# First attention: maximum pass with two buffers of two banks, exponent pass with two buffers of one bank

**Trace summary.** One profiled execution on the slowest core, in us unless ns is written; L12 is line 12 of the kernel. 1 busy time (PEld: TensorE's weight loads), 2 busy tenths in 40 slices (PEclk: granted clock), 3 DMA queues, 4 the chain that ended last, 5 costly groups with the idle time before them and its releaser, 6 DMA issues. The chain is left out here.

```text
span 1423.5 us, 24447 instructions
## 1 busy us (share of the span) xinstructions
PE 1189.8 (84%) x7410; PEld 599.0 (42%) x7410; DVE 1138.8 (80%) x3621; ACT 876.3 (62%) x1244; POOL 649.1 (46%) x802
## 2 busy tenths in 40 slices
PE   2878898898887859899999998849888888889864
PEld 0112222222222347677787777512333333333343
DVE  4768888888888887899999998956776666767667
ACT  1157677777776766688888887504555455555642
POOL 2412433443422684455565557733445355342345
PEclk9989999999999769999999999956999999999977
DMA  4232112112110001111111111111111111110001
GB/s 136 75 135 64 38 36 63 41 33 69 44 26 2 2 2 52 34 51 44 44 48 48 44 44 38 44 49 35 46 30 25 48 33 31 37 38 14 3 8 52
DMA packets 59379, 60.67 MB, mean 43 GB/s; under 512 B 12280, under 2 KB 49784, under 8 KB 59000
## 3 DMA queue, kind: packets, MB, share of 16 engines
q1 hardware_dynamic: 59272, 59.37, 14.9%
HBM read 46.34 MB, written 12.45 MB: 41 GB/s over the span
## 5 line engine op out<-in xcount | busy, mean ns | idle before, releaser
L517 ACT ACTIVATE arena<-PB 128x1024 f32<-128x1024 f32 (+3 forms) x512 | 441.3, 864 | 316.2 <-PE PB L434 180.3
L452 PE MATMUL PA<-ops 48*128 48x512 bf16 (+3 forms) x1024 | 329.3, 371 | 78.3 <-DVE MX L617 41.1
L617 DVE TENSOR_REDUCE MX<-PA 128x1 f32<-128x512 f32 x512 | 329.4, 680 | 78.1 <-PE PA L452 76.2
L612 DVE CUSTOM_DVE_ANT_0 W<-PA,W 128x256 f32<-128x256 f32 (+3 forms) x512 | 235.9, 485 | 123.8 <-issue 122.6
L428 PE MATMUL PB<-ops 50*128 50x512 bf16 (+3 forms) x1024 | 304.5, 363 | 23.9 <-DMA ops<-MT 22.8
L452 PEld LDWEIGHTS PA<-ops 48*128 48x128 bf16 x1024 | 82.9, 94 | 400.2 <-DVE MX L617 207.5
L414 PE MATMUL PV<-arena,VO 128*32 128x512 f32 (+3 forms) x2048 | 246.6, 555 | 5.4 <-ACT arena L517 5.3
L1064 DVE TENSOR_TENSOR HL<-arena,HH 128x512 fp32r<-128x512 f32 x256 | 231.5, 937 | 1.3 <-ACT HH L1268 1.2
L1264 ACT ACTIVATE arena<-PB,W 128x512 f32<-128x512 f32 x256 | 177.1, 692 | 74.2 <-DVE HL L1064 44.4
L1268 ACT ACTIVATE HH<-PB,W 128x512 fp32r<-128x512 f32 x256 | 177.2, 692 | 0.0
L543 POOL TENSOR_TENSOR MS<-zero,MX 128x16 bf16<-128x16 f32 x64 | 13.7, 214 | 339.7 <-DVE MX L617 203.9
(11 more groups left out here) (163 smaller groups left out, 1810.5 us busy)
## 6 DMA issues: line engine op xcount, KB each, us to landing
G<-gates SPq DMA_DIRECT2D x64, 256.0 KB, 3.3
scratch_q<-SPL SPq DMA_DIRECT2D x48, 128.0 KB, 2.3
ops<-scratch_q SPq DMA_DIRECT2D x128, 48.0 KB
ops<-scratch_q SPq DMA_DIRECT2D x128, 32.0 KB
ops<-MT SPq DMA_DIRECT2D x256, 2.0 KB
W<-w_dram SPq DMA_DIRECT2D x2, 2048.0 KB, 10.5
scratch_k<-SPL SPq DMA_DIRECT2D x24, 128.0 KB, 2.3
ops<-scratch_k SPq DMA_DIRECT2D x64, 48.0 KB
```

Of the source, the lines that this page charges most:

```text
L452: m = pe.matmul(PA[j % 2][:, 0:keys(i)], QO[r, bi % 2, h // 2, i * 128:(i + 1) * 128], KO[r, bi % 2, keys_at(h), 0:keys(i)], start=True, s ...
L517: nc.scalar.activation(P[:, u % 4, 2 * half:2 * half + 2, q0(t):T], PB[half][:, :].rearrange("p (j s) -> p j s", j=2)[:, :, q0(t):T], ACT. ...
L612: ins = nc.vector.tensor_tensor_reduce(out=MASKED[:, j % 2, 0:keys(i)], in0=PA[j % 2][:, 0:keys(i)], in1=mask_w[:, T - keys(i):T], scale=1 ...
L617: ins = nc.vector.tensor_reduce(mx, PA[j % 2][:, 0:keys(i)], AX.X, ALU.max)
```

**Starting point.**

- median of 3 runs: 1433.46 us (1430.16 to 1436.06)
- profiled execution: 1425.3 us, span 1423.5 us
- TensorE matmul: 1189.8 us busy, 84%
- VectorE: 1138.8 us, 80%
- ScalarE: 876.3 us, 62%
- GpSimd: 649.1 us, 46%
- granted TensorE clock, mean: 0.926

**Computes.**

```python
q = (jnp.einsum('btk,ok->bto', x, Wq) / scale).reshape(b, t, H, hd)
kk = (jnp.einsum('btk,ok->bto', x, Wk) / scale).reshape(b, t, H, hd)
v = jnp.einsum('btk,ok->bto', x, Wv).reshape(b, t, H, hd)
dot = jnp.einsum('bthd,bshd->bhts', q, kk)
att = jax.nn.softmax(dot, axis=-1)
out = jnp.einsum('bhts,bshd->bthd', att, v).reshape(b, t, k)
return jnp.einsum('btk,ok->bto', out, Wu) + bu
```

**Patch.** The six banks of PA and PB become one PSUM tensor, cut anew for the attention without a mask: banks 0 to 3 are two maximum buffers of two banks, banks 4 and 5 two exponent buffers of one bank. A maximum instruction reduces two heads and releases both. An exponent instruction does one head and is signalled by itself, so four of them make a unit. TensorE waits for the first head of a maximum pair only, and for each exponent bank by itself. The order of the matmuls is the same. The causal attention and the other parts see the banks where they were.

```diff
@@ -201,8 +201,14 @@
         XOT = sb("XOT", [128, T])
         Y = sb("Y", [128, NT, D])
 
-        PA = [psum("PA0", [128, 512]), psum("PA1", [128, 512])]
-        PB = [psum("PB0", [128, 1024]), psum("PB1", [128, 1024])]
+        PS = psum("PS", [128, 6 * 512])
+
+        def banks(first, n):
+            return PS[:, first * 512:(first + n) * 512]
+        PA = [banks(0, 1), banks(1, 1)]
+        PB = [banks(2, 2), banks(4, 2)]
+        PAIR_A = [banks(0, 2), banks(2, 2)]
+        ONE_B = [banks(4, 1), banks(5, 1)]
         PV = psum("PV", [128, 512])
         PM = psum("PM", [128, 512])
         PMb = PM[:, :].bitcast(BF16)
@@ -332,6 +338,7 @@
             kg = HG // share
             KROWS = kv_heads * HD
             QK_DMAS, M_DMAS = 4 * SPLITS, 2 * MAX_PARTS
+            EXPS = 2 if causal else HG
             keys_at = (lambda h: h // share) if share > 1 else (lambda h: h // 2)
 
             def keys(i):
@@ -406,7 +413,7 @@
                 def values(b, bi, u):
 
                     g, t = divmod(u, NT)
-                    pe.wait_ge(S["p_ready"], (b * UNITS + u + 1) * 2)
+                    pe.wait_ge(S["p_ready"], (b * UNITS + u + 1) * EXPS)
                     if t == 0 and not (isinstance(b, int) and b == 0 and g == 0):
                         pe.wait_ge(S["ot_ready"], b * NG + g)
                     for j in range(HG):
@@ -418,14 +425,20 @@
                 def score_t(b, bi, u, half, j):
 
                     g, t = divmod(u, NT)
-                    n = b * UNITS * 2 + u * 2 + half
                     h = g * HG + half * 2 + j
+                    first = isinstance(b, int) and b == 0 and u == 0
                     if half == 0 and j == 1 and t == 0:
                         pe.wait_ge(m_loaded[g], (b + 1) * 16 * M_DMAS)
-                    if j == 1 and not (isinstance(b, int) and b == 0 and u == 0):
-                        pe.wait_ge(S["p_ready"], n - 1)
+                    if causal:
+                        if j == 1 and not first:
+                            pe.wait_ge(S["p_ready"], b * UNITS * 2 + u * 2 + half - 1)
+                        bank = PB[half][:, j * 512:(j + 1) * 512]
+                    else:
+                        if not (first and half == 0):
+                            pe.wait_ge(S["p_ready"], (b * UNITS + u) * HG + half * 2 - j)
+                        bank = ONE_B[j]
                     r = rows_of(h % 2, 0, ROWS)
-                    m = pe.matmul(PB[half][:, j * 512 + q0(t):j * 512 + T],
+                    m = pe.matmul(bank[:, q0(t):T],
                                   KO[r, bi % 2, keys_at(h), t * 128:(t + 1) * 128], QO[r, bi % 2, h // 2, q0(t):T],
                                   start=True, stop=not causal)
                     if causal and j == 0:
@@ -433,7 +446,7 @@
                             at = k * 512 + q0(t)
                             m = pe.matmul(PB[half][:, at:at + 128], mask_b[:, :], ident_b[:, :],
                                           start=False, stop=True)
-                    if j == 0:
+                    if j == 0 or not causal:
                         m.then_inc(S["b_full"], 1)
 
                 def score(b, bi, u, j):
@@ -446,10 +459,17 @@
                         pe.wait_ge(filled, fills)
                     if j == 0 and t == 0:
                         pe.wait_ge(qk_loaded[g], (b + 1) * 16 * QK_DMAS)
-                    if not (isinstance(b, int) and b == 0 and u == 0 and j < 2):
-                        pe.wait_ge(S["a_free"], n - 1)
+                    first = isinstance(b, int) and b == 0 and u == 0
+                    if causal:
+                        if not (first and j < 2):
+                            pe.wait_ge(S["a_free"], n - 1)
+                        bank = PA[j % 2]
+                    else:
+                        if j % 2 == 0 and not first:
+                            pe.wait_ge(S["a_free"], n - 2)
+                        bank = PAIR_A[j // 2][:, j % 2 * 512:(j % 2 + 1) * 512]
                     r = rows_of(h % 2, 0, TERM_ROWS)
-                    m = pe.matmul(PA[j % 2][:, 0:keys(i)], QO[r, bi % 2, h // 2, i * 128:(i + 1) * 128],
+                    m = pe.matmul(bank[:, 0:keys(i)], QO[r, bi % 2, h // 2, i * 128:(i + 1) * 128],
                                   KO[r, bi % 2, keys_at(h), 0:keys(i)], start=True, stop=True)
                     m.then_inc(S["a_full"], 1)
 
@@ -510,14 +530,19 @@
                     g, t = divmod(u, NT)
                     for half in (0, 1):
                         if "attend" in st:
-                            n = b * UNITS * 2 + u * 2 + half
-                            act.wait_ge(S["b_full"], n + 1)
                             if half == 0 and not (isinstance(b, int) and b == 0 and u < 4):
                                 act.wait_ge(S["pv_done"], b * UNITS + u - 3)
-                            nc.scalar.activation(
-                                P[:, u % 4, 2 * half:2 * half + 2, q0(t):T],
-                                PB[half][:, :].rearrange("p (j s) -> p j s", j=2)[:, :, q0(t):T],
-                                ACT.Exp).then_inc(S["p_ready"], 1)
+                            if causal:
+                                act.wait_ge(S["b_full"], b * UNITS * 2 + u * 2 + half + 1)
+                                nc.scalar.activation(
+                                    P[:, u % 4, 2 * half:2 * half + 2, q0(t):T],
+                                    PB[half].rearrange("p (j s) -> p j s", j=2)[:, :, q0(t):T],
+                                    ACT.Exp).then_inc(S["p_ready"], 1)
+                            else:
+                                for j in (1, 0):
+                                    act.wait_ge(S["b_full"], (b * UNITS + u) * HG + half * 2 + 2 - j)
+                                    nc.scalar.activation(P[:, u % 4, 2 * half + j, :], ONE_B[j],
+                                                         ACT.Exp).then_inc(S["p_ready"], 1)
 
                         if half == 0 and "attend" in st and t == 0 and g > 0:
                             first = isinstance(b, int) and b == 0 and g == 1
@@ -604,17 +629,22 @@
                 def maximum(b, bi, u, j):
                     g, t = divmod(u, NT)
                     i = NT - 1 - t
+                    at = j % 2 * 2 + j // 2
+                    if not causal:
+                        if j % 2:
+                            v.wait_ge(S["a_full"], b * UNITS * NT + u * NT + j + 1)
+                            nc.vector.tensor_reduce(
+                                MX[:, bi % 2, g, i, :].rearrange("p (r k) -> p r k", r=2)[:, :, j // 2],
+                                PAIR_A[j // 2].rearrange("p (r s) -> p r s", r=2), AX.X, ALU.max
+                            ).then_inc(S["a_free"], 2)
+                        return
                     v.wait_ge(S["a_full"], b * UNITS * NT + u * NT + j + 1)
-                    at = j % 2 * 2 + j // 2
                     mx = MX[:, bi % 2, g, i, at:at + 1]
-                    if causal:
-                        nc.vector.memset(carry[:, j % 2:j % 2 + 1], 0.0)
-                        ins = nc.vector.tensor_tensor_reduce(
-                            out=MASKED[:, j % 2, 0:keys(i)], in0=PA[j % 2][:, 0:keys(i)],
-                            in1=mask_w[:, T - keys(i):T], scale=1.0, scalar=-3e38, op0=ALU.add, op1=ALU.max,
-                            accum_out=mx)
-                    else:
-                        ins = nc.vector.tensor_reduce(mx, PA[j % 2][:, 0:keys(i)], AX.X, ALU.max)
+                    nc.vector.memset(carry[:, j % 2:j % 2 + 1], 0.0)
+                    ins = nc.vector.tensor_tensor_reduce(
+                        out=MASKED[:, j % 2, 0:keys(i)], in0=PA[j % 2][:, 0:keys(i)],
+                        in1=mask_w[:, T - keys(i):T], scale=1.0, scalar=-3e38, op0=ALU.add, op1=ALU.max,
+                        accum_out=mx)
                     ins.then_inc(S["a_free"], 1)
 
                 def project(b, bi, u, i):
@@ -713,7 +743,7 @@
                     sp.wait_ge(S["q_scratch"], (b + 3) * 16 * SPLITS)
                     sp.wait_ge(S["k_scratch"], (b + 3) * 16 * SPLITS)
                     if "attend" in stages(bi):
-                        sp.wait_ge(S["b_full"], (b * UNITS + (g + 1) * NT) * 2)
+                        sp.wait_ge(S["b_full"], (b * UNITS + (g + 1) * NT) * EXPS)
                     sk, sq = scratch["k"][bi % 2], scratch["q"][bi % 2]
                     n = SPLITS * HD
                     if share == 1:
```

**Effect.** Run time went down by 0.89%.

The changed kernel took 1421.39 us (median of 5 runs, 1417.21 to 1423.51) against 1433.46 us (1430.16 to 1436.06): the ratio is 0.9911, with a 95% interval from 0.9884 to 0.9937, 12 us faster. Its profiled execution took 1421.4 us (span 1419.6 us) against 1425.3 us. That execution of the kernel before lies 8 us under its median, so the two traces can show about 4 of the 12 us.

The account below looks back on a forecast made before the run. It took the loop of TensorE's scores and VectorE's two banks to bound the first attention, 3.2 us a unit. Saving 13 us in full units and about 1 us in scoring units gave 1419, likeliest 1420 us, range 1399 to 1443.

Parts of the forecast that it names:

- VectorE's two banks were the loop to break: First attention: TensorE writes scores only two banks ahead; VectorE drains both during 0.99 us of values; 32.9 us of waits.
- The new loop of the exponents: First attention after the change: bank written, values, first exponent and two exponents of 1.20 us close a loop of 3.03 us.
- The delay of 0.2 us: First attention, one unit in four: the drain of PV delays the next exponents by perhaps 0.2 us, giving 3.08 us.
- The gain per unit: Full units of the first attention: 3.08 us against 3.2, 0.12 us in each of some 112, 13 us.
- The lead at the start: Units of the first attention that only score: a gain of about 1 us in all.
- a unit of 3.35 us everywhere: Slower case, chance 0.20: ScalarE can't run ahead, TensorE's miscellaneous items and ScalarE's evictions enter the new loop; 1450 us.
- the total of 1420 us: Whole kernel: 1433 - 14 = 1419, likeliest 1420 us; faster by over 0.5% with chance 0.57.

**Why the prediction was right, and where it was not.**

**The main cause.** The kernel is 0.9% faster (1421.39 against 1433.46 us) because TensorE can now write the scores of four heads ahead of VectorE's maximum where it had room for two. With the four banks and one reduce for each head, as before, the kernel took 1416.9 us (ratio 0.9919, against 0.9911 for the whole change). With the exponents' part alone and the maximum pass as before it took 1435.73 us (ratio 1.0049). These two kernels differ only in the banks of the maxima, and by 18.8 us. So the room gives the gain, some 19 us; the exponent buffers of one bank are the price, about 7 us; and the merged reduce (1214 ns for two heads against twice 680) adds nothing that can be measured.

In what follows a unit is the work on 4 heads and 128 tokens, 16 of them to a sequence, timed from one product with the values to the next; an undisturbed unit is one in which nothing but its own loop is waited for. The middle is the second to the seventh of the eight sequences.

**That VectorE's two banks were the loop to break: right.** The prediction said that VectorE drains both banks during the 0.99 us of the values and runs dry. With four banks the undisturbed unit went from 3.09 to 2.91 us, and it did so with either form of the reduce; with two banks it stayed at 3.09 us with either form of the exponents. The Trainium skill, page "Perfetto Trace Analysis", section "Matmuls", says that independent groups of matmuls should rotate through different PSUM banks so that the emptying of one overlaps the writing of the next; the trace agrees (from 160 to 400 us the waits of TensorE's weight loads that a maximum ended came to 111.0 us before and to 15.6 us after, and those that an exponent ended to 24.1 us after). All eight banks were in use in both kernels here: what counted was to which of two loops they were given.

**The new loop of the exponents: right in its make, 0.12 us too long.** The prediction said that the exponents would close a new loop: bank written, values, first exponent, two exponents, 3.03 us together. Measured, it is 2.91 us, with the same links but two exponents in 1.11 us where it had 1.20 (four of them took 2.22 us in a row): one alone takes 597 ns, but two in a row took 1.08 to 1.12 us, so the second starts about 0.1 us before the first has ended. The delay of 0.2 us that it expected once in four units, when ScalarE copies the finished product out of its bank, is there too (in the seventh sequence every fourth unit takes 3.08 to 3.17 us).

**The gain per unit: the step that failed.** The prediction took the unit before as 3.2 us, an average with its stalls in it, and compared it with a loop without stalls, 3.08 us, in 112 units (there are 120 with both passes): 13 us. Loop against loop it is 3.09 against 2.91 us, which is larger; but average against average it is almost nothing: the six middle sequences took 308.3 us against 311.7, 3.4 us. What the short units gain, the units at the end of each sequence lose. TensorE comes sooner to the transpose of the next maxima, but GpSimd, which splits the keys ahead of them, is not as much sooner ready: TensorE waits for it 2.4 us in place of 2.0, in five of the eight sequences. The unit there takes 4.9 to 5.5 us where it mostly took 4.5, and each time the clock falls behind it to the lower of its two levels, 1.2 GHz (before in two of the five), so that the next unit takes 3.9 to 4.8 us where it mostly took 3.09.

**The lead at the start: missed, and as large as the rest.** For the eight units that only take maxima the prediction gave 1 us. They gave 7.5 us (the values begin at 56.9 us, were 64.4 us). TensorE has long other work there, the projections, in which VectorE emptied its two banks and stood still for some 1.85 us, three times; with four banks it has twice the work in hand, and the first of these waits is 0.64 us. With one reduce for each head they begin at 58.1 us, so 6.3 of the 7.5 us are the room.

**The end: missed.** In the last half sequence there are no maxima to hide the exponents, and the narrower buffers show. The last sequence took 58.3 us in place of 51.5, and nearly the same (58.2 us) with the exponents' part alone. The prediction named this danger only as a unit of 3.35 us everywhere; it was 2.88 against 2.51 us, and only there. That is not all of the loss: the mean granted clock of the last sequence was 0.77 in place of 0.90, and a unit at the lower level took 4.18 us. With four banks and one reduce for each head the clock there was 0.85, and the sequence took 55.4 us. How much of the 6.8 us is the loop and how much the clock is not separated by any run.

So the total of 1420 us was met by terms that were not those of the sum, and that it came within 2 us is luck: in the traces the gain of 1 us at the start was 7.5, that of 13 us in the units was about 5, and a loss of 7 us at the end was not in the sum. The sum of what the traces show in the first attention is 5.7 us, that of the whole profiled pair 3.9 us. The other 8 of the 12 us lie between that pair and the medians, and where they are is not shown.

**What stays open.** Whether the clock falls because TensorE stalls or because of the load of the shorter units. The place of the falls follows the stall: when GpSimd split the maxima first, the fall moved from there to the next place where TensorE stood, and with a further move to a third. But the stall alone does not make it. With units of 3.09 us a wait of 2.0 us for GpSimd was followed by a fall in three sequences of ten (two of five in the kernel before, one of five with the exponents' part alone), and one of 1.6 to 2.5 us for the transfer of the maxima in three of six, the longest three. With units of 2.91 us waits of 1.6 to 2.1 us were followed by a fall in four of five, and those of 2.3 to 2.8 us in all sixteen. The Trainium skill, page "TensorE: Matmul & The Clock Gate", section "Part 1: The HAM clock gate", says that a hardware block sets the clock by how busy TensorE has been, with half rate as the state of an idle array. The trace agrees in that each fall in the middle sequences stands behind a stall; that falls were more frequent with the shorter units at waits up to 2.1 us (four of five against five of fifteen, few cases) is what the runs show beside it. A kernel without any stall was tried, with GpSimd's split and SyncE's store both moved, but its stall only moved (1431.16 us), so its time isn't known.

**What to carry to other kernels.**

Where TensorE feeds two consumers, give the PSUM banks to the consumer that runs dry while TensorE does other work, and look at each stretch in which one consumer is missing: there the narrowed one becomes the loop. Compare a loop with a loop and an average with an average: the undisturbed unit gained 0.18 us, the average 0.04 (3.4 us over 96 units). And before counting a gain that recurs, look for the engine that isn't made faster but is waited for once per round; here it was GpSimd, for which TensorE waited 2.0 us a sequence before and 2.4 after, in five of the eight, and changing its order alone made the kernel before half a per cent faster (ratio 0.9947; 1418.46 against 1429.25 us).

**What was not expected of the hardware.**

Two exponents of 128x512 in a row took 1.08 to 1.12 us, where one alone took 0.60, and four reduces of 680 ns took 2.68 us: sums of single durations come out 1 to 11% too high. In the kernel whose units were shortened from 3.09 to 2.91 us the mean granted clock of the middle stretch (126 to 438 us) was 0.96 in place of 0.99, and in the last sequence it was 0.77 in place of 0.90.
